# Four graph layers on one core: edge rows kept on chip, tile tables moved into the first layer, |x| summed among the slots, degrees from 32-wide products

## The chip, the cores and the metric

The kernel runs on one core of one Trainium2 chip. The metric is device time in microseconds (us). TensorE (PE in the profile; PEld is its weight load), VectorE (DVE), ScalarE (ACT), GpSimd (POOL) and SyncE (SP) run instruction streams of their own and meet through semaphores. A letter q behind an engine (ACTq, SPq) means its instruction queue, which also issues DMAs.

## The reference

A graph of N = 3125 nodes, E = 50,000 edges and 256 features goes through four blocks, each followed by a layer norm of x plus the block's result:

```python
edge_index = jnp.stack([src, dst])
x = _layernorm(x + _L0_gnn_ref(x, L0_gnn_W, L0_gnn_b, edge_index), axis=-1)     # mean of W x + b over in-edges
x = _layernorm(x + _L1_gnn_ref(x, L1_gnn_W, L1_gnn_b, gamma, beta, edge_index), axis=-1)  # three GCN layers
x = _layernorm(x + _L2_gnn_ref(x, edge_index, edge_attr_64, ...), axis=-1)      # gated messages, one gate per edge
x = _layernorm(x + _L3_gnn_ref(x, src, dst, ...), axis=-1)                      # attention, 2 heads
```

The first two blocks need, of the edges, only how often each pair (src, dst) occurs and the degree of each node. In the inputs src is uniform and dst = 3125 u^2 with u uniform in 0 to 1; the edges come sorted by dst. So the number of edges whose dst lies below d is about 50,000 sqrt(d / 3125).

## The kernel before, in words

`graph_network` builds the program as phases. Each has its own semaphores; between two phases all engines meet in a barrier, the semaphores are cleared, and they meet again (`Semaphores.release`, L239). So a phase ends when the last engine has issued its last instruction, the DMA issues of its queue among them.

1. `index_tables` (L38 to L226). SP loads src, dst and dst shifted by one edge, 400 edges on each of 125 partitions. ACT's queue issues the load of x in five pieces (L90), and ACT then takes |x| of each (L94). DVE makes four fields per edge (src, dst, lane in the source's 125-node block, a shifted dst), which SP writes to DRAM as `pairs` (L105). DVE then counts the edges below each of 26 block borders (L156), finds whether the edges are unsorted (L160 to L164), and with small products on PE (L208 to L217) derives the tables of the 416 edge tiles (`tbeg`, `tend`, `bucket`, `first`, `e0`) that later phases read. Last, PE sums |x| over the nodes, as a row (L221) and as two columns (L224), and DVE makes the scales `x_row` and `x_col` of them (L198 to L201).
2. `sort_edges` does nothing when the edges are sorted, as here.
3. `slot_tables` (L477 to L603). SP reads `pairs` back as `nat`, 128 edges in a row, a column of 128 edges per partition (L516). DVE and PE turn this into slots: a slot is a column of 128 edges cut to one window of W = 20 destinations. There are 391 columns and 157 windows, so 547 slots at most.
4. `count_slots` (L606 to L730). For each slot DVE makes a one-hot matrix of lanes (L660) and one of (window offset, source block) (L661), and PE multiplies them into one of 8 PSUM banks (L689), window w in bank w mod 8. When the slots of a window are done, ACT copies the bank to `counts` as fp8 (L722) and fills it with zeros (L726); PE waits for the zeros of the last window of every four slots. The one-hots have a ring of 8. Every 12 slots PE loads its bank numbers from a table. In windows below 60, ACT looks after every sixth window for counts above 15 (L716); the looks for the other windows come after the last window. When all windows are out, PE sums `counts` over sources with a vector of ones, 25 products for each of 7 groups of destinations (L695), DVE copies each row (L670), PE turns the row into 25 columns (L700), and the sum of the looks decides whether the path for dense counts runs (`dense`, L675). Meanwhile DVE scales x and splits it in two fp16 halves (L662 to L667). GpSimd only issues the copy of the edge attributes (L648); SP loads the first 240 edge tiles (L252).
5. `count_beyond`: only if `dense`, which is not so here.
6. `conv_layers` (L733 to L1115). Four layers; in each PE multiplies both halves of the features with `counts` (L875), 25 steps for each of 7 groups, and projects (L918). SP loads the remaining 176 edge tiles in layers 0 and 1. Before layer 1, DVE adds 1 to the diagonal of `counts` (L1077).
7. `gated_messages`, `update_nodes`, `attention`: the diff leaves them as they are.

## Time and profile before

| | us |
|---|---|
| median of 3 runs | 2535.92 (2533.31 to 2536.91) |
| profiled execution, its own time | 2533.44 |
| its span in the trace | 2531.7 |
| `index_tables`, up to the first instruction of `slot_tables` | 0 to 56.0 |
| `slot_tables`, up to the first one-hot | 56.0 to 81.3 |
| `count_slots`, up to the last eviction | 81.3 to 340.7 |
| `count_slots`, degrees and looks, up to the first instruction of `conv_layers` | 340.7 to 396.7 |

Over the whole span PE is busy for 82% of the time, DVE for 63%, ACT for 50% and POOL for 24%. Start times are microseconds from the start of the span. "idle before <- X" on a row says how long the engine did nothing before it and what ended that. A row "x5" stands for five instructions and spans them all. PEclk is the clock granted to TensorE as a share of its full speed.

### The profile page before, as it was taken

What the parts mean: (1) busy time and instruction counts of PE and PEld (TensorE: products, weight loads), DVE (VectorE), ACT (ScalarE), POOL (GpSimd) and SP (SyncE); (2) the same over time, 40 slices, a digit from 0 to 9 for tenths busy, and PEclk for the clock granted to TensorE, in tenths of its full rate; (3) what the DMA queues carried; (4) which work ended last, traced back from release to release, by engine and by line L of the source; (5) the groups of instructions that cost most, each with busy time, mean ns of one, the idle gap of its engine ahead of it and who ended that gap; (6) DMA issues with size and microseconds to landing.
All of it is one profiled execution on the core that took longest, in us unless ns stands there. A gap on an engine that the chain in (4) does not pass through costs nothing. (4 is left out here: it accounts for less than half of the span.)

```text
span 2531.7 us, 36338 instructions
## 1 busy us (share of the span) xinstructions
PE 2084.3 (82%) x9303; PEld 1161.5 (46%) x9304; DVE 1591.0 (63%) x4038; ACT 1278.2 (50%) x1973; POOL 616.5 (24%) x633
## 2 busy tenths in 40 slices
PE   1676687989999999659999999999682787788787
PEld 1333233554555545437777777776461122222223
DVE  4999851231121212347777777777267999999996
ACT  1289991231222222235555545454253877777786
POOL 0000000000121112247777777777000000000000
PEclk9898887999999999869999999999795898898897
DMA  2600001000000000023333333334000000000000
GB/s 86 203 3 2 2 1 27 1 5 2 1 5 1 1 5 17 25 72 105 105 102 104 105 98 103 102 100 94 23 1 6 1 1 9 1 9 9 8 1 20
DMA packets 129818, 99.18 MB, mean 39 GB/s; under 512 B 77064, under 2 KB 114816, under 8 KB 129426
## 3 DMA queue, kind: packets, MB, share of 16 engines
q0 software_dynamic: 22784, 70.58, 9.8%
q1 hardware_dynamic: 103748, 23.78, 5.1%
q10 hardware_dynamic: 3150, 3.20, 0.4%
q8 instruction: 62, 1.02, 0.2%
q14 instruction: 74, 0.61, 0.1%
HBM read 90.21 MB, written 20.03 MB: 44 GB/s over the span
## 5 line engine op out<-in xcount | busy, mean ns | idle before, releaser
L875 PE MATMUL cv_py<-counts,part 125*128 125x500 fp8e4 (+1 forms) x2800 | 539.2, 355 | 12.8 <-DVE counts L1077 12.1
L1229 POOL DMA_INDIRECT gm_hs<-table,gm_slot x416 | 454.0, 1091 | 182.1 <-issue 100.2
L1774 PE MATMUL at_pn<-at_w,heads 125*65 125x500 f32 (+1 forms) x700 | 354.8, 620 | 95.8 <-DVE at_w L2015 95.4
L875 PEld LDWEIGHTS cv_py<-counts,part 125*128 125x128 f16 x2800 | 258.7, 98 | 289.6 <-DVE part L1114 12.5
L1261 PE MATMUL gm_pg<-gm_W,gm_hid 128*128 128x256 f32 x1664 | 389.2, 387 | 0.0
L1261 PEld LDWEIGHTS gm_pg<-gm_W,gm_hid 128*128 128x128 f32 x1664 | 309.7, 191 | 82.3 <-issue 44.5
L1294 ACT ACTIVATE gm_high<-gm_gate 128x1024 f16<-128x1024 f32 x104 | 109.9, 1057 | 270.6 <-DVE gm_gate L1329 269.0
L689 PE MATMUL cs_acc<-cs_oh_k,cs_oh_s 128*125 128x500 bf16 x547 | 176.0, 454 | 84.7 <-ACT cs_acc L726 43.0
L2015 DVE SCALAR_TENSOR_TENSOR at_w<-at_e,counts 125x500 f32<-125x500 f32 (+1 forms) x350 | 210.5, 618 | 10.2 <-ACT at_e L1880 8.3
L1971 DVE SCALAR_TENSOR_TENSOR at_best<-at_masks,logit,at_best 125x500 f32<-125x500 f32 (+1 forms) x336 | 211.7, 674 | 0.8 <-ACT at_masks L1850 0.8
L1335 DVE SCALAR_TENSOR_TENSOR gm_low<-gm_gate,gm_high 128x1024 f16<-128x1024 f32 x104 | 127.5, 1226 | 129.8 <-ACT gm_high L1294 129.8
L1346 DVE SCALAR_TENSOR_TENSOR aggr<-gm_pa,aggr 125x256 f32 x416 | 175.4, 422 | 44.7 <-PE gm_pa L1271 0.2
L661 DVE TENSOR_SCALAR cs_oh_k<-cs_iota,slot_key 128x500 bf16<-128x500 int16 x547 | 190.3, 348 | 0.0
L977 POOL TENSOR_TENSOR cv_work<-cv_work,row_gamma 125x1024 f32<-125x1024 f32 (+1 forms) x21 | 44.3, 2112 | 597.9 <-ACT cv_work L1013 597.9
L1774 PEld LDWEIGHTS at_pn<-at_w,heads 125*65 125x65 f32 x700 | 84.2, 151 | 230.1 <-DVE at_w L2015 177.8
L689 PEld LDWEIGHTS cs_acc<-cs_oh_k,cs_oh_s 128*125 128x125 bf16 x547 | 83.7, 156 | 176.5 <-issue 168.4
L1090 DVE SCALAR_TENSOR_TENSOR cv_a<-cv_po,dinv,row_b 125x256 f32<-125x256 f32 x75 | 31.3, 477 | 207.6 <-PE cv_po L918 205.0
L1247 PE MATMUL gm_ph<-gm_attr_t,gm_W 64*128 64x256 f32 x832 | 119.9, 407 | 46.5 <-DVE gm_b2p L1316 39.6
L660 DVE TENSOR_SCALAR cs_oh_s<-cs_iota_lane,slot_lane 128x128 bf16<-128x128 int16 x547 | 137.7, 252 | 21.1 <-PE cs_acc L689 18.2
L1883 ACT ACTIVATE at_e<-at_leaky,at_el_low 125x500 f32<-125x500 f32 (+1 forms) x175 | 115.6, 660 | 49.7 <-DVE at_w L2015 49.0
L1329 DVE SCALAR_TENSOR_TENSOR gm_gate<-gm_gate,gm_hs 128x1024 f32<-128x1024 f32 x104 | 126.7, 1219 | 21.7 <-ACT gm_gate L1289 15.6
L1289 ACT ACTIVATE gm_gate<-gm_pg 128x1024 f32<-128x1024 f32 x104 | 106.4, 1023 | 62.3 <-PE gm_pg L1261 59.8
(304 smaller groups left out, 2808.9 us busy)
## 6 DMA issues: line engine op xcount, KB each, us to landing
gm_attr_t<-attr_t SPq DMA_DIRECT2D x416, 32.0 KB
attr_t<-in_edge_attr_t POOLq DMA_DIRECT2D x1, 12500.0 KB
edge_all<-pairs SPq DMA_DIRECT2D x416, 1.0 KB, 1.6
gm_hs<-table,gm_slot POOLq DMA_INDIRECT x416
X<-in_x ACTq DMA_DIRECT2D x5, 625.0 KB
table<-X SPq DMA_DIRECT2D x6, 500.0 KB
out<-at_y POOLq DMA_DIRECT2D x6, 500.0 KB, 8.2
pairs<-row SPq DMA_DIRECT2D x1, 781.2 KB
```

What stands on the lines that cost most here:

```text
L660: v.tensor_scalar(oh_s[:, r, :], iota_lane[:], tab["slot_lane"][:, t:t + 1], None, ALU.is_equal)
L661: v.tensor_scalar(oh_k[:, r, :], iota[:], tab["slot_key"][:, t:t + 1], None, ALU.is_equal).then_inc(onehot, 1)
L689: nc.tensor.matmul(acc[:, bass.ds(banks[t % (3 * BLOCK)], 1), 0:W * NB].rearrange("p a n -> p (a n)"), oh_s[:, t % RING, 0:P], oh_k[:, t % ...
L875: m = nc.tensor.matmul(py[:, g % 2, h, 0:k * P], part[:, i, h * 128:(h + 1) * 128], C[:, i, s0 * P:(s0 + k) * P], start=first and n == 0, ...
L1229: p.indirect_dma_start(out=hs[:, q, j, :], out_offset=None, in_=dram["table"], in_offset=bass.IndirectOffsetOnAxis(ap=slot[:, q, j:j + 1], ...
L1261: m = nc.tensor.matmul(pg[:, j, :], hid[:, q, j % 2, i, j // 2 * ET:(j // 2 + 1) * ET], W2[:, i, :], start=False, stop=False, skip_group_c ...
L1329: v.scalar_tensor_tensor(msg[:, q, :, :], gate[:, q, :, :], 1.0, hs[:, q, :, :], ALU.add, ALU.mult).then_inc(msg_done, 1)
L1335: v.scalar_tensor_tensor(low[:, q, :, :], msg[:, q, :, :], 64.0, high[:, q, :, :], ALU.mult, ALU.subtract).then_inc(lowd, 1)
L1346: v.scalar_tensor_tensor(s, pa[:, q, j, :], 1.0 / 128, s, ALU.mult, ALU.add).then_inc(added, 1)
L1774: nc.tensor.matmul(pn[:, n % 2, 0:k * P], H[:, i, n % 2, :], w[:, u % WB, 0:k * P], start=first, stop=last).then_inc(used, 1)
L1971: ins = v.scalar_tensor_tensor(b, t, logit[:, 0, i, h:h + 1], b, ALU.min, ALU.max)
L2015: v.scalar_tensor_tensor(w[:, u % WB, 0:k * P], e[:, q, 0:k * P], 1.0, C[:, i, s0 * P:(s0 + k) * P], ALU.min, ALU.mult).then_inc(weighed, 1)
```

## The change

`index_tables` is replaced by `edge_rows`. It loads src and dst at once in the layout of `nat` (a column of 128 edges per partition, in runs of 512 bytes), makes the fields there, and leaves `nat` in place for `slot_tables`; `pairs` is still written to DRAM, and only `count_slots` waits for it. The histogram and the tile tables go to the first layer, where they are made from the degrees; |x| and its sums go to `count_slots`. In `count_slots` every fourth one-hot of lanes is made by GpSimd, the PSUM banks of the windows are 6 instead of 8, counts are stored times 16, and a count too large for fp8 is found by the sum of all degrees and by a check of the diagonals on GpSimd instead of by ACT's looks. The degree products have 32 output columns instead of one, four of them side by side at partitions 0, 32, 64 and 96 of one bank, and are issued between slots when their windows are out; two banks serve them and the sums of |x|. The edge tiles are loaded in quarters, one per layer. The core of the diff:

```diff
+def edge_rows(nc, ctx, dram, tab):
...
             @block.scalar
             def _(a):
+                a.wait_ge(next_zeroed, 1)
+                load(a, next_i, "dst", 1, next_in)
                 for k in range(NB // XB):
+                    a.dma_start(tab["X"][:, k * XB:(k + 1) * XB, :],
+                                dram["x"][k * XB * P:(k + 1) * XB * P, :].rearrange("(b p) f -> p b f", p=P)).then_inc(tab["x_in"][k], 16)
...
             @block.sync
             def _(sp):
+                sp.wait_ge(zeroed, 2)
+                load(sp, dst_i, "dst", 0, dst_in)
+                load(sp, src_i, "src", 0, src_in)
                 sp.wait_ge(rows_made, 1)
...
+                v.wait_ge(src_in, 48)
+                link(v.tensor_copy(nat[:, :, :, 0], src_i[:]))
+                link(v.tensor_scalar(tile[:], nat[:, :, :, 0], -float(P // 2), 1.0 / P, ALU.add, ALU.mult))
...
+def tile_tables_tensor(pe, nc, tl, per_block, step):
+
+    pe.wait_ge(tl["const"], 6)
+    if step == 0:
+        nc.tensor.matmul(tl["ps_col"][:, 0:1], per_block, tl["ones"][0:P, :], start=True, stop=True).then_inc(tl["counted"], 1)
+    if step == 1:
+        pe.wait_ge(tl["deltas"], 1)
+        nc.tensor.matmul(tl["ps_tend"], tl["ntb"][:], tl["tri25"][:], start=True, stop=True)
+        nc.tensor.matmul(tl["ps_col"][:, 1:2], tl["tri25"][:], tl["ntb"][:], start=True, stop=True).then_inc(tl["ends"], 1)
+    if step == 2:
+        pe.wait_ge(tl["past_done"], 1)
+        nc.tensor.matmul(tl["ps_t"], tl["ones25"][:], tl["past"][:], start=True, stop=True)
+        nc.tensor.matmul(tl["ps_e"], tl["delta"][:], tl["past"][:], start=True, stop=True).then_inc(tl["sums"], 1)
...
-BANKS = 8
+BANKS = 6
+LOOP_LAG = 4
+X_AT = 160
+QUAD = 32
...
+        def deg_products(g):
+
+            s0, k = GROUPS[g]
+            need(nc.tensor, deg_out, g - 1)
+            if g == 0:
+                nc.tensor.wait_ge(x_step, 2)
+            for i in range(NB):
+                q = i % 4 * QUAD
+                m = nc.tensor.matmul(acc[q:q + QUAD, BANKS + g % 2, 0:k * P], first32[:],
+                                     counts[:, i, s0 * P:(s0 + k) * P], start=i < 4, stop=i >= NB - 4,
+                                     skip_group_check=True)
+            m.then_inc(deg_summed, 1)
...
+                def loops_of(b):
+
+                    g.wait_ge(evicted, -(-(b + 1) * P // W))
+                    past = loop_past[:] if b else loop_sum[:]
+                    g.tensor_tensor(loop_now[:], counts[:, b, b * P:(b + 1) * P], eye[:], ALU.mult).then_inc(loop_step, 1)
+                    g.wait_ge(loop_step, max(1, 3 * b))
+                    g.tensor_scalar(past, loop_now[:], -CAP * C1, 0.0, ALU.add, ALU.max).then_inc(loop_step, 1)
...
+                for t in range(SLOTS):
+                    if t % 4 == 3:
+                        if t >= RING:
+                            g.wait_ge(pe_done, t - RING + 1)
+                        g.tensor_scalar(oh_s[:, t % RING, :], iota_lane[:], tab["slot_lane"][:, t:t + 1], None,
+                                        ALU.is_equal).then_inc(narrow, 1)
...
+                g.wait_ge(split, XB)
+                for n in range(0, NB, XB):
+                    g.wait_ge(high, n // XB + 1)
+                    if n // XB % 2:
+                        g.tensor_tensor(halves[1][:, n:n + XB, :], scaled[:, n:n + XB, :], halves[0][:, n:n + XB, :],
+                                        ALU.subtract)
...
             @block.vector
-                    v.tensor_scalar(oh_s[:, r, :], iota_lane[:], tab["slot_lane"][:, t:t + 1], None, ALU.is_equal)
+                    if t % 4 != 3:
+                        v.tensor_scalar(oh_s[:, r, :], iota_lane[:], tab["slot_lane"][:, t:t + 1], None, ALU.is_equal)
                     v.tensor_scalar(oh_k[:, r, :], iota[:], tab["slot_key"][:, t:t + 1], None, ALU.is_equal).then_inc(onehot, 1)
+                    if t == X_AT + NB + RING:
+                        v.wait_ge(x_summed, 1)
...
+                    for g in range(NG):
+                        if t == NCOL - 1 + windows_of(g) + RING:
+                            deg_copy(g)
...
+                v.tensor_scalar(tab["deg"][:], acc[0:P, 0, 0:NB], 1.0 / C1, None, ALU.mult, ALU.add,
+                                accum_out=lost[:]).then_inc(over_step, 1)
...
             @block.tensor
+                    need(pe, narrow, (t + 1) // 4)
...
+                    b = t - X_AT
+                    if 0 <= b < NB:
+                        pe.wait_ge(x_abs, b // XB + 1)
+                        nc.tensor.matmul(acc[0:P, BANKS, 0:D], ones16[:], absx[:, b, :], start=b == 0, stop=b == NB - 1,
+                                         skip_group_check=True)
+                        for h in range(2):
+                            m = nc.tensor.matmul(acc[:, BANKS + 1, 2 * b + h:2 * b + h + 1], absx[:, b, h * 128:(h + 1) * 128],
+                                                 ones16[:, 0:1], start=True, stop=True, skip_group_check=True)
...
+                    for g in range(NG):
+                        if t == NCOL - 1 + windows_of(g):
+                            pe.wait_ge(evicted, windows_of(g))
+                            deg_products(g)
...
             @block.scalar
-                    if w < EARLY and w % OVER == OVER - 1:
-                        look(w // OVER)
-                for m in range(EARLY // OVER, len(chunks)):
-                    look(m)
+                for n in range(0, NB, XB):
+                    a.wait_ge(split, n // XB + 1)
+                    a.copy(halves[0][:, n:n + XB, :], scaled[:, n:n + XB, :]).then_inc(high, 1)
...
+TABLE_STEPS = (2, 6, 11)
...
-                    if L < 2:
-                        half = (NT - EDGES_EARLY) // 2
-                        load_edges(nc, sp, dram, tab, EDGES_EARLY + L * half, EDGES_EARLY + (L + 1) * half, edges_in[L])
+                    if L == 0:
+                        sp.wait_ge(tl["done"], 1)
+                    load_edges(nc, sp, dram, tab, L * NT // 4, (L + 1) * NT // 4, edges_in[L])
...
                         for i in range(1, NB - 1):
                             step(i, False, False)
+                            if L == 0 and g == 0 and i in TABLE_STEPS:
+                                tile_tables_tensor(pe, nc, tl, tab["deg"][:], TABLE_STEPS.index(i))
...
                     if L == 0:
+                        tile_tables_vector(v, tab, tl)
                         scales(v)
```

`windows_of(g)` is the number of windows that the first destinations up to the end of group g fill: 25, 50, 75, 100, 125, 150 and 157.

## Rows read from the trace of the kernel before

**Rows 1.** windows; us, then PE, PEld, DVE, ACT, POOL busy (count), PEclk, DMA
```profile
82.00:120.00 38.00, 29.80 (x88) 14.72 (x89) 38.00 (x181) 12.95 (x21) 0.20 (x1) 0.81 1.00 318
...
160.00:200.00 40.00, 28.39 (x96) 13.05 (x94) 40.00 (x191) 37.78 (x57) 0.00 (x0) 0.96 0.09 2
```

**Rows 2.** timeline, first 82 us; start, length, engine (q: its queue), line
```profile
0.81 32.76 ACTq L90 DMA_DIRECT2D X<-in_x  x5
...
8.91 0.52 DVE L138 CAST row<-src_i 125x400 f32<-125x400 int32 x1 [7.56 <-DMA src_i<-in_src]
...
50.18 1.75 DVE L201 RECIPROCAL x_row<-x_bound 125x256 f32<-125x256 f32 x1
56.00 0.53 POOL L522 MEMSET sl_nat<- 128x512 f32 x1 [52.49 <-POOLq L242]
...
61.73 0.61 DVE L544 CAST sl_fields<-sl_nat 128x512 f16<-128x512 f32 x1 [9.80 <-DMA sl_nat<-pairs]
...
81.31 0.25 DVE L660 TENSOR_SCALAR cs_oh_s<-cs_iota_lane,slot_lane 128x128 bf16<-128x128 int16 x1 [2.62 <-POOL cs_ones L645]
```

**Rows 3.** windows of line L722 alone: busy, evictions (x)
```profile
81.00:193.70 112.70, 26.39 (x44) 0.88 0.42 116
```

**Rows 4.** timeline: three one-hots; the last wait for TensorE; two evictions
```profile
120.17 0.26 DVE L660 TENSOR_SCALAR cs_oh_s<-cs_iota_lane,slot_lane 128x128 bf16<-128x128 int16 x1
...
120.34 0.35 DVE L661 TENSOR_SCALAR cs_oh_k<-cs_iota,slot_key 128x500 bf16<-128x500 int16 x1
120.59 0.26 DVE L660 TENSOR_SCALAR cs_oh_s<-cs_iota_lane,slot_lane 128x128 bf16<-128x128 int16 x1
...
193.78 0.59 ACT L722 ACTIVATE counts<-cs_acc 125x500 fp8e4<-125x500 f32 x1 [0.34 <-PE cs_acc L689]
...
329.04 0.59 ACT L722 ACTIVATE counts<-cs_acc 125x500 fp8e4<-125x500 f32 x1
...
330.29 0.59 ACT L722 ACTIVATE counts<-cs_acc 125x500 fp8e4<-125x500 f32 x1
```

**Rows 5.** timeline, from the last evictions to the first layer
```profile
335.60 5.09 ACT L722 ACTIVATE counts<-cs_acc 125x500 fp8e4<-125x500 f32 x8
...
340.75 35.06 PE L695 MATMUL cs_acc<-counts,cs_ones 125*1 125x500 fp8e4 x175 [3.55 <-ACT counts L722]
...
376.18 8.30 PE L700 MATMUL cs_acc<-cs_ones,cs_deg_row 1*125 1x1 f32 x50 [0.37 <-DVE cs_deg_row L670]
...
388.26 0.71 ACT L716 ACTIVATE cs_junk<-counts,cs_minus_cap 125x500 bf16<-125x500 fp8e4 x1
...
396.72 0.42 SPq L823 DMA_DIRECT2D cv_work<-in_L_gnn_W  x1
```

**Rows 6.** source line L716, durations in ns min/median/max
```profile
L716 ACT ACTIVATE cs_junk<-counts,cs_minus_cap x27: 711/2794/2796, 118.7 to 388.3; 125x3000 bf16<-125x3000 fp8e4 x26, 125x500 bf16<-125x500 fp8e4 x1
```

**Rows 7.** timeline of TensorE in the index stage
```profile
33.09 1.75 PE L216 MATMUL ps_t<-past,ones 25*128 25x416 f32 x2 [0.89 <-DVE past L189]
...
41.27 1.33 PE L221 MATMUL ps_row<-absx,ones 125*125 125x256 bf16 x5 [1.40 <-ACT absx L94]
...
48.09 1.52 PE L224 MATMUL ps_xcol<-ones,absx 125*128 125x1 bf16 x50
```

**Rows 8.** timeline of attention: VectorE twice, GpSimd once
```profile
1993.77 0.73 DVE L2005 SCALAR_TENSOR_TENSOR at_leaky<-at_rows,at_el_rest 125x500 f32<-125x500 f32 x1
...
1996.90 1.72 DVE L2005 SCALAR_TENSOR_TENSOR at_leaky<-at_rows,at_el_rest 125x500 f32<-125x500 f32 x1
...
1996.75 1.33 POOL L1718 TENSOR_TENSOR at_apart<-at_rows 125x500 f32<-125x500 f32 x1 [36.02 <-ACT at_rows L1859]
```

**Rows 9.** GpSimd groups by line; count, busy us, mean ns
```profile
L977 POOL TENSOR_TENSOR cv_work<-cv_work,row_beta 125x1024 f32<-125x1024 f32 x18 | 42.2, 2343 | 1.4
...
L1718 POOL TENSOR_TENSOR at_apart<-at_rows 125x125 f32<-125x125 f32 x2 | 0.9, 474 | 20.5 <-ACT at_rows L1859 20.5
...
L1712 POOL CAST at_eye<-at_eye 125x125 bf16<-125x125 f32 x1 | 0.3, 290 | 0.1
```

More of the change, by code:

```diff
@@ L226, in _, with tile_constants @@
-                last.then_inc(x_summed, 1)
+                nc.tensor.matmul(ps_back[:], backs[:], ones[:], start=True, stop=True).then_inc(back_sum, 1)
+def tile_constants(g, tl):
+    g.memset(tl["ones25"][:], 1.0).then_inc(tl["const"], 1)
+    g.memset(tl["tri25"][:], 1.0).then_inc(tl["const"], 1)
+    g.memset(tl["ones"][:], 1.0).then_inc(tl["const"], 1)
+    g.wait_ge(tl["const"], 3)
+    g.affine_select(out=tl["tri25"][:], in_=tl["tri25"][:], compare_op=ALU.is_ge, fill=0.0, base=0,
+                    pattern=[[1, NB]], channel_multiplier=-1).then_inc(tl["const"], 1)
+    g.iota(tl["iot"][:], pattern=[[1, NT]], base=0, channel_multiplier=0,
+           allow_small_or_imprecise_dtypes=True).then_inc(tl["const"], 1)
+    g.iota(tl["i128"][:], pattern=[[ET, NT]], base=0, channel_multiplier=0,
+           allow_small_or_imprecise_dtypes=True).then_inc(tl["const"], 1)
@@ L229, with tile_buffers @@
+def tile_buffers(sb, sem):
+    tl = {n: sb("tl_" + n, s, F32) for n, s in (
+        ("ones25", [NB, 128]), ("tri25", [NB, NB]), ("ones", [P, 1]), ("iot", [NB, NT]), ("i128", [1, NT]), ("past", [NB, NT]),
+        ("e0f", [1, NT]), ("cntb", [NB, 1]), ("ntb", [NB, 1]), ("tendb", [NB, 1]), ("delta", [NB, 1]))}
+    for n in ("const", "chain", "counted", "deltas", "ends", "past_done", "sums", "done"):
+        tl[n] = sem("tl_" + n)
+    return tl
 class Semaphores:
@@ new lines, in _ @@
+                for g in late:
+                    deg_copy(g)
+                v.wait_ge(loop_step, 3 * NB - 1)
+                v.tensor_scalar(over[:], loop_sum[:], 0.5, None, ALU.is_gt, ALU.add,
+                                accum_out=over_sum[:]).then_inc(over_summed, 1)
+                for n in range(0, NB, 2 * XB):
+                    v.wait_ge(high, n // XB + 1)
+                    v.tensor_tensor(halves[1][:, n:n + XB, :], scaled[:, n:n + XB, :], halves[0][:, n:n + XB, :], ALU.subtract)
@@ L707, in _ @@
                 for k in range(BANKS):
-                    a.copy(acc[:, k, 0:W * NB], zeros[:]).then_inc(zeroed, 1)
-                def look(m):
-                    first, many = chunks[m]
-                    a.wait_ge(evicted, first + many)
-                    if m:
-                        a.wait_ge(overd, m)
-                    a.activation(junk[:, :, 0:many * W], counts[:, :, first * W:(first + many) * W], ACT.Relu,
-                                 bias=minus_cap[:], accum_out=over[:, m:m + 1]).then_inc(overd, 1)
+                    a.copy(acc[0:P, k, 0:W * NB], zeros[:]).then_inc(zeroed, 1)
+                for k in range(NB // XB):
+                    a.wait_ge(tab["x_in"][k], 16)
+                    a.activation(absx[:, k * XB:(k + 1) * XB, :], X[:, k * XB:(k + 1) * XB, :], ACT.Abs).then_inc(x_abs, 1)
                 for w in range(NW):
@@ L2237, in phase @@
             own.release()
+        shared = Semaphores(nc)
+        tab["written"] = shared.semaphore("written")
+        tab["x_in"] = [shared.semaphore(f"x_in{k}") for k in range(NB // XB)]
         tab["edge"] = sb("edge_all", [ET, NT, 2])
@@ L2257, in graph_network @@
                     for n in ("b", "gamma", "beta")}
-            phase(conv_layers, dram, tab, rows)
+            own = Semaphores(nc)
+            own.held += shared.held
+            conv_layers(nc, own, dram, tab, rows)
+            own.release()
         tab["heads"] = sb("heads", [P, NB, 2, 65])
```

452 lines of the change are left out of this document (225 added, 227 removed).

## The prediction

> **What bounds the kernel now.** All edits lie in the first 404 us and in the first layer, so I read that stretch stage by stage. I take the windows first, for what is full in each; then the timeline across every barrier, for what ended last; then the durations of what moves. The late stages keep their code, and I carry their time over.
>
> The index stage ends twice. ACT's queue takes until 33.6 us only to issue the five loads of x, and the sums of |x| wait for the last of them: VectorE ends with x_row at 51.93, and the next phase begins at 56.00, 4.1 us later (two barriers). VectorE then idles for the read-back of `nat` until 61.73 and has its first one-hot at 81.31 [rows 2].
>
> Counting has two limits, one after the other. From 82 to 200 us VectorE is busy in every microsecond [rows 1]: one-hots start 0.17 and 0.25 us apart, 0.42 us per slot [rows 4]. ACT waits for TensorE the last time at window 43, at 193.78 [rows 3, 4]. From there on ACT sets the end: an eviction and its zeroing take 1.255 us (329.04 to 330.29), and three looks of 2.67 us net still come. The last eight evictions, without zeros, end at 340.7 [rows 4, 5].
>
> The tail is ACT's alone. Its looks run without a gap from 340.6 to 389.1, about 2.98 us each (2.79 and the read of the sum), 16 of them and a short one [rows 5, 6]. The degree products (35.1 us) and their turning (8.3 us) lie beside them and end at 384.5. The next phase starts at 396.7 [rows 5].
>
> **1. Index stage, gain 19 us (13 to 22).** In the new phase VectorE has src at about 12 us (8.91 now [rows 2]; I add 3 us for three times the descriptors) and eight passes of 0.4 to 1.0 us, and is through at some 20. That is not the end of the phase: ACT's queue must still issue x, 32.8 us of issue [rows 2], now behind three loads of the shifted dst. I put 1.9 us on the later start and 3 us on the 1173 short runs that share the engines: 38.5. With no such cost it is 35.5, with twice it 44. Then 4.1 us for the two barriers: VectorE starts `slot_tables` at 42.7 instead of 61.73, for `nat` is already there. The constants of GpSimd (2.3 us) lie beside its first five passes (3 us). So the sum here is 61.7 - 42.7 = 19.0, not the 35 us that VectorE's own end would suggest. Two more constants ahead of the first one-hot cost 0.3 us: counting starts at 62.6 instead of 81.3, a gain of 18.7.
>
> **2. Counting, from first one-hot to last eviction, loss 6 us (gain 15 to loss 27).** Before: 259.4 us. By the law of dst, the windows up to w hold 390 sqrt((w+1)/157) + w slots. At p us per slot ACT becomes the limit where 1.255/p slots fill a window; the stretch lasts slots x p, plus the remaining windows to 156 at 1.255. Zeros left out at the end give back 0.62 each (8 before, 6 now). At p = 0.42 the crossing is at window 61 with 307 slots: 128.9 + 118.8, plus the three looks (8.0), less 4.9, plus 0.6 for the last eviction; a lag of 8 us makes it the measured 259.4, and I keep that lag.
>
> *Looks out:* 8 us off, for the earlier ones hid in ACT's idle time. *One-hots of lanes on GpSimd:* four slots need 0.25 x 4 + 0.17 x 3 = 1.52 us of VectorE instead of 1.68, p = 0.38; the formula gives 241.5. But the rows speak of a shared resource. In the attention phase a VectorE row that takes 0.73 takes 1.72 when it meets a GpSimd row of 1.33 us that began 0.15 us before [rows 8]: VectorE stood for 0.99 us, three quarters of it. GpSimd's price for 125x125 is 0.29 (a cast) to 0.47 (two inputs) [rows 9]. I take the cast, as nearest to one input and one scalar, and three quarters of it held: 0.22 per four slots, p = 0.435, crossing at window 68, 257.4 us. Held in full at the two-input price, p = 0.4975 and 280.5 us. Those rows have two inputs in VectorE's instruction and the one-hots have one; that leaves the 241.5 open.
>
> The Trainium skill (SBUF — State Buffer, "SBUF: two separate sides") says that GpSimd and VectorE lock a shared port pair for a whole instruction, also against VectorE instructions with one input in a two-port mode, and that the loser fully blocks. By that rule the lock applies to these one-hots; without it the sum would be 16 us better. The trace agrees for two inputs, 0.99 us in [rows 8]; no row shows it for one.
>
> *Sums of |x| among slots 160 to 184:* VectorE adds 2.5 us (x_row alone takes 1.75 [rows 2]). TensorE adds 1.33/5 + 2 x 0.03 = 0.33 us a slot [rows 7] on top of its 0.21 to 0.42, more than VectorE's 0.435 leaves it; the ring hides a part. I take 7 us for both, bounds 2.5 and 12 (25 x 0.33 and more). This is in VectorE's stretch, so all of it counts. ACT's |x| (five of 1.3 us) fits in the idle time before the first eviction, 16 us into the phase. GpSimd's first one-hot comes after its constants and DMA issue: 1 us. Six banks hold 7.5 us of ACT's work, which covers five bursts of degree products even if the four side by side run one by one (5.2 us each at 0.21 us a product, 35.1/175 [rows 5]); cover gone, it would be 1 to 2 us a burst, which the range holds. Sum: 257.4 + 7 + 1 = 265.4.
>
> **3. Tail, gain 38 us (33 to 41).** After the last eviction: the seventh group (about 1 us), its copy (0.3), 25 turnings at 8.3 us [rows 5], whose weights are now 128 rows but still 125 columns, then the sum, the test and two small ops (1.2): 11 us. From the last look's end to the next phase pass 7.6 us now (389.1 to 396.7), under 1 of it for the sum and the test, so the barriers are 7. So 18 us stand where 396.7 - 340.7 = 56 stand now. Beside it ACT makes five pieces of the high half (1.3 each, 6.5), VectorE three and GpSimd two pieces of the low half; two GpSimd pieces of 1280 elements cost 2.9 each (2.34 for 1024 [rows 9]) and end at about +10, just under cover. If they queue behind VectorE it is 16.
>
> **4. First layer, loss 4.7 us (2 to 6).** TensorE is full there. The two 416-wide table products take 3.3 us (the first 1.75 [rows 7]), the small ones 1.2, one VectorE op 0.2. VectorE's share waits nobody: 11 steps pass between the first table step and the last, and `scales` is first needed at the end of the second group. SP's edge tiles, 0.7 us each, 104 per layer, fit into layers of about 150 us; the third block's table store queues behind them for 77 us and has as long again.
>
> **Sum.** 18.7 - 6.0 + 38 - 4.7 = 46 us off the profiled execution's 2533.44: 2487.4. The median of the runs is 2.5 us above that execution, so I predict 2490.
>
> **The rivals.** *A, no lock:* GpSimd's one-hots are free (one input only; ACT-bound part unchanged). Then counting is 16 us shorter: 2474, and with the |x| work hidden 2469. For: VectorE's one-hots have one tensor input. Against: [rows 8]. *B, heavy lock:* the price of 0.47, p = 0.4975, 23 us more: 2513. For: GpSimd has to run on an engine that VectorE never leaves idle. Against: the cast row. *C, slower than before:* GpSimd is the pace of all 547 slots, because a compare with a scalar per partition takes it as long as a 1024-wide tensor op, 2.34 us [rows 9], instead of 0.29. It decides from 2.27 us up: 137 x 2.27 = 311, the 265 of above plus the 46 gained. At 2.34 it is 321, and the time 2490 + 56 = 2546. Against: all one-input rows of 128 or fewer columns are below 0.3. *D, the new test says "dense"*: then the dense path runs, hundreds of us more. Counts times 16 up to 240 keep four significant bits, so the sum of degrees is exact; I give it 1%.
>
> **How the numbers follow.** Forecast 50%, A 24%, B 20%, C 3%, D 1%, and 2% for several small losses that eat it all. The forecast's own range is 2478 to 2500 (index 13 to 22, |x| 2.5 to 12). To hold 8 in 10 I go from 2463, A with a quick index stage, to 2516, B. About 0.2% (5 us) is what a measurement can tell: faster 0.94, same 0.02, slower 0.04.
>
> **What would show it.** Step 1: VectorE's first instruction of `slot_tables` stands at about 43, and ACTq's issue ends 4 us before it; if it stands near 25, the issue does not hold the barrier. Step 2: starts of the wide one-hots, mean over four slots: 0.38 (A), 0.44, 0.50 (B); some of VectorE's one-hots stretch by some 0.2 us beside a GpSimd row, or none does; the last eviction lies 265 us after the first one-hot. Step 3: 11 us from the last eviction to `dense`, TensorE last. Step 4: the first layer 4 to 5 us longer. The forecast is wrong if the phase of counting ends more than 15 us from 328 us (62.6 + 265.4), or if an idle gap of ACT appears after window 70.

## The result, and the profile after

The changed kernel takes 2459.5 us (median of 4 runs, 2458.68 to 2463.99) against 2536.41 (4 runs): ratio 0.9695, 95% interval 0.9681 to 0.971. The prediction was 2490 with a range of 2463 to 2516. The direction was right, the size was not: 77 us were gained instead of 46, and the time lies 3.5 us below the range.

The profiled execution of the changed kernel took 2463.99 us, span 2462.2. This is its timeline up to the first one-hot (start, length, engine, line):

```profile
2.56 23.02 ACTq L81 DMA_DIRECT2D X<-in_x  x5
8.63 0.62 DVE L122 CAST nat<-er_src_i 128x512 f32<-128x512 int32 x1 [7.56 <-DMA er_src_i<-in_src]
...
14.93 0.15 DVE L135 TENSOR_SCALAR unsorted<-er_ps 1x1 int32<-1x1 f32 x1 [0.37 <-PE er_ps L141]
...
29.63 0.62 DVE L539 CAST sl_fields<-nat 128x512 f16<-128x512 f32 x1 [14.56 <-PEq L226]
...
49.43 0.26 DVE L722 TENSOR_SCALAR cs_oh_s<-cs_iota_lane,slot_lane 128x128 bf16<-128x128 int16 x1 [2.81 <-POOL cs_ones L666]
```

VectorE is through at 15.1 and then idles for 14.56 us, until ACT's queue has issued x (25.58) and the barriers are passed (4.0 us later). That is the mechanism forecast, but issuing x takes 23.0 us instead of the 32.8 of [rows 2]. The windows of the wide one-hots alone (busy, count) give the pace of counting, 74 slots in 30 us or 0.405 us each, where the kernel before made 96 in 40 (0.417):

```profile
80.00:110.00 30.00, 23.73 (x74) 1.00 0.40 127
...
170.00:200.00 30.00, 23.82 (x74) 1.00 0.01 1
```

And the timeline from the last evictions to the first layer, which answers [rows 5]:

```profile
299.29 1.89 ACT L813 ACTIVATE counts<-cs_acc 125x500 fp8e4<-125x500 f32 x3 [1.89 <-PE cs_acc L770]
...
301.23 0.56 PE L643 MATMUL cs_acc<-counts,cs_first 125*32 125x125 fp8e4 x25 [1.43 <-ACT counts L813]
...
301.71 10.11 PE L793 MATMUL cs_acc<-cs_ones,cs_deg_rows 128*125 128x1 f32 x50
...
303.65 7.37 POOL L703 TENSOR_TENSOR part<-cs_scaled,part 125x1280 f16<-125x1280 f32 x2 [0.65 <-ACT part L820]
...
312.94 0.21 DVE L755 TENSOR_SCALAR dense<-cs_acc,cs_over 1x1 int32<-1x1 f32 x1
320.58 0.42 SPq L921 DMA_DIRECT2D cv_work<-in_L_gnn_W  x1
```

Stage by stage, from the two profiled executions (first take: ScalarE's first copy of the first layer's sums):

| stage | before | after | gain | forecast |
|---|---|---|---|---|
| start to first one-hot | 81.3 | 49.4 | 31.9 | 18.7 |
| first one-hot to last eviction's end | 259.4 | 251.8 | 7.6 | -6.0 |
| last eviction to next phase | 56.0 | 19.4 | 36.6 | 38 |
| next phase to first take | 30.8 | 32.7 | -1.9 | -4.7 |
| first take to the end | 2104.2 | 2108.9 | -4.7 | 0 |

The last row lies in stages whose code the change leaves alone, and the forecast put it at nothing. 3.0 us of it sit in the gathers of the third block (671.1 us before, 674.1 after). They take 668.4 to 671.1 us in the five traces of kernels built on the one before (669.8 in the mean), and 668.5 to 675.8 in the eleven built on the changed one (673.5 in the mean, 673 or more in nine). So a loss of some 4 us there seems to come with the change; no run tells why. The profiled execution of before lies 3 us below the median of its kernel, that of after 4.5 above: the spans differ by 69.5 us and the medians by 77.

In what follows a kernel is read by its stages, each from one trace. Counting took 250.4 to 251.7 us in five kernels with the counting code of the changed kernel, and 259.2 and 260.8 us in two with that of the kernel before, so a term of less than 2 us is not apart from none. Medians of four runs move by up to 5 us where the stages are the same. Counting is given from the first wide one-hot, 0.2 us after the first one-hot: 259.2 and 251.6.

### The profile page after: what moved, and what is told of

The parts are those of the page before. It is cut to its first block and busy times, and to the rows that moved or that the text cites. A ratio compares the mean times of both kernels' runs of the same rounds, so it can differ in the third digit from the quotient of the medians.

```text
span 2462.2 us, 36746 instructions
## 1 busy us (share of the span) xinstructions
PE 2051.5 (83%) x9303; PEld 1146.0 (47%) x9304; DVE 1577.9 (64%) x3858; ACT 1209.9 (49%) x1924; POOL 821.4 (33%) x851
## 3 DMA queue, kind: packets, MB, share of 16 engines
q0 software_dynamic: 22848, 70.61, 10.3%
## 5 line engine op out<-in xcount | busy, mean ns | idle before, releaser
L1335 POOL DMA_INDIRECT gm_hs<-table,gm_slot x416 | 459.3, 1104 | 182.7 <-issue 100.8
L723 DVE TENSOR_SCALAR cs_oh_k<-cs_iota,slot_key 128x500 bf16<-128x500 int16 x547 | 181.3, 351 | 0.0
L691 POOL TENSOR_SCALAR cs_oh_s<-cs_iota_lane,slot_lane 128x128 bf16<-128x128 int16 x136 | 147.8, 1093 | 49.9 <-PE cs_acc L770 47.5
L770 PEld LDWEIGHTS cs_acc<-cs_oh_k,cs_oh_s 128*125 128x125 bf16 x547 | 78.7, 145 | 158.9 <-issue 127.0
L1824 POOL TENSOR_TENSOR at_apart<-at_rows 125x500 f32<-125x500 f32 (+1 forms) x14 | 18.2, 1299 | 362.9 <-ACT at_rows L1965 362.9
```

The costliest lines, as they stand in the source:

```text
L691: g.tensor_scalar(oh_s[:, t % RING, :], iota_lane[:], tab["slot_lane"][:, t:t + 1], None, ALU.is_equal).then_inc(narrow, 1)
L723: v.tensor_scalar(oh_k[:, r, :], iota[:], tab["slot_key"][:, t:t + 1], None, ALU.is_equal).then_inc(onehot, 1)
L770: nc.tensor.matmul(acc[0:P, bass.ds(banks[t % (3 * BLOCK)], 1), 0:W * NB].rearrange("p a n -> p (a n)"), oh_s[:, t % RING, 0:P], oh_k[:, t ...
L1335: p.indirect_dma_start(out=hs[:, q, j, :], out_offset=None, in_=dram["table"], in_offset=bass.IndirectOffsetOnAxis(ap=slot[:, q, j:j + 1], ...
```

## Experiments on the index stage: who holds up the issue of x

**x cut by partitions, in the changed kernel.** The same bytes, in loads of 112 and 13 partitions.

```diff
-a.dma_start(tab["X"][:, ...], x[...].rearrange("(b p) f -> p b f", p=P))
+for lo, hi in ((0, 112), (112, P)):
+    a.dma_start(tab["X"][lo:hi, ...], x[...].rearrange("(b p) f -> p b f", p=P)[lo:hi])
```

> The changed kernel, with each of the five loads of x cut by partitions into 0:112 and 112:125 (ten issues instead of five). In the changed kernel ScalarE's queue issues x from 2.56 to 25.58 us, at 111 GB/s and a DMA share of 0.3, and slot_tables opens at 29.6 us though VectorE is done at 15.1. Theory A (five of the sixteen DMA engines carry a load of 125 partitions; the Trainium skill, DMA: Bandwidth & Descriptors, Why a DMA increments its semaphore by 16 and not by 1, gives the same as the largest divisor of the rows up to 16): the share rises to 0.8 or more, the issues end by about 12 us, VectorE's 15.1 us becomes the gate, slot_tables opens at 19 to 20 us, total 2459.5 - 10 = about 2449.5 us. Theory B (the issue is paced by the number of descriptors or by memory, whatever the partitions): the issues still end at 24 to 27 us, ten of them perhaps later, total 2459 to 2462 us.

Measured: 2448.34 us (2442.71 to 2455.05), ratio 0.9646 (0.9627 to 0.9664). Windows of the stretch in which x is issued; the last three columns are the granted clock, the busy share of the DMA engines and GB/s. The changed kernel, first the whole stretch, then four microseconds of it after src has landed:

```profile
3.00:26.00 23.00, 0.19 (x2) 0.11 (x2) 5.90 (x10) 0.00 (x0) 0.71 (x2) 1.00 0.44 146
...
9.00:13.00 4.00, 0.00 (x0) 0.00 (x0) 3.86 (x7) 0.00 (x0) 0.00 (x0) 1.00 0.34 111
```

This one:

```profile
3.00:11.00 8.00, 0.00 (x0) 0.00 (x0) 3.41 (x6) 0.00 (x0) 0.71 (x2) 1.00 1.04 247
```

And its timeline:

```profile
2.56 8.04 ACTq L82 DMA_DIRECT2D X<-in_x  x10
...
13.76 0.15 DVE L137 TENSOR_SCALAR unsorted<-er_ps 1x1 int32<-1x1 f32 x1 [0.37 <-PE er_ps L143]
...
17.71 0.62 DVE L541 CAST sl_fields<-nat 128x512 f16<-128x512 f32 x1 [3.80 <-PEq L228]
```

Ten issues take 8.0 us where five took 23.0. VectorE is the gate now, the first one-hot comes 10.7 us earlier, and the median 11. Theory A holds as far as the shares can show it: loads of 125 partitions keep the DMA engines busy for a third and move 111 GB/s, and the same bytes cut at 112 keep them busy throughout. That it is five engines, and which, no view shows.

**The same cut in the kernel before.**

> The kernel before, with each of its five loads of x cut by partitions into 0:112 and 112:125, nothing else. There the issue runs from 0.81 to 33.57 us, and src, dst, next (all of 125 partitions) share the time. Theory A (five engines for 125 partitions): x's issue ends by about 15 us, |x| and its sums, which wait for the last load, come some 15 us earlier, the stage's end is then set by VectorE's rows and the write and reload of the pairs; slot_tables opens 10 to 15 us earlier (at 41 to 46 us instead of 56), total 2536 - 12 = about 2524 us. Theory B (paced by descriptors or memory): no change, 2534 to 2540 us.

Measured: 2526.16 us, ratio 0.9971 (0.9958 to 0.9983). The issue of x takes 15.5 us instead of 32.8, but the first one-hot comes only 4.9 us earlier. Theory A was right on the issue and wrong on what was late next: VectorE's 25 passes over dst, 0.57 us each, end at about 31 us, and what hangs on them (the tile tables, then the sums of |x| behind their products on TensorE) sets the stage. In the kernel before the slow load was half hidden; the change took away what hid it.

**The edge loads back on 125 partitions**, in the changed kernel: each of the three cut into partitions 0:125 and 125:128.

```diff
-eng.dma_start(out[:, 0:FULL, :], ...)
+for lo, hi in ((0, 125), (125, ET)):
+    eng.dma_start(out[lo:hi, 0:FULL, :], ...[lo:hi])
```

> The changed kernel, with the three loads of edge indices (dst, src, dst shifted by one; 128 partitions of 512 bytes a column) each cut into partitions 0:125 and 125:128, so same bytes, layout and arithmetic, one more issue each. Theory A (125 partitions go to five engines, which x uses too): 0.59 MB more stand before x on the same five engines, at 110 GB/s that is 5 us; x's issue ends at 29 to 31 us instead of 25.6, src lands later than 8.6 us, total 2459.5 + 4 = about 2463.5 us. Theory B (the shape over the engines does not matter, the gain of the load came from the cheaper layout or from fewer bytes): x's issue ends within 1 us of 25.6, total 2459 to 2461 us.

Measured: 2461.2 us (2458.59 to 2466.08), ratio 0.9704. src lands at 14.1 instead of 8.6, x's issue ends at 28.75 instead of 25.58, the first one-hot comes at 53.6, 4.2 later. Theory A again in kind, but smaller: it had 29 to 31 for the end of the issue, and the median is only 1.7 us above the changed kernel's. The issue lasts 25.8 us instead of 23.0, so the shape of the edge loads is worth 2.8 us of it. The window of the issue:

```profile
3.00:29.00 26.00, 0.19 (x2) 0.11 (x2) 5.90 (x10) 0.00 (x0) 0.71 (x2) 1.00 0.41 131
```

**The edge rows read back from memory**, in the changed kernel.

```diff
+sp.wait_ge(tab["written"], 16 * WRITES)
+for k in range(CH): sp.dma_start(nat[0:n, k, ...], dram["pairs"][...]).then_inc(rows_in, 16)
 ...
+v.wait_ge(rows_in, 16 * CH)
```

> The changed kernel, with the edge rows read back from memory in slot_tables, as the kernel before did (four loads on SyncE's queue, after the wait for the writing of the pairs; VectorE waits for them), though they still stand on chip. In the kernel before VectorE waited 5.7 us from the phase's start (56.00 to 61.73) for that. Theory 1 (the round trip costs what its wait showed): slot_tables' first row at 29.6 + 4 to 6 us, first one-hot at 54 to 56 us, total 2459.5 + 5 = about 2464.5 us. Theory 2 (the writing of the pairs, which shares engines with x until 37 us, is now the last, and the round trip is dearer): pairs' writing and x's data end at 33 to 37 us, then 2 us of loads, first row at 37 to 40 us, total + 8 to + 11, 2467 to 2471 us.

Measured: 2472.54 us, ratio 0.9751 (0.9731 to 0.9771). Theory 2: the round trip costs 10.9 us, as the loads stand behind x's data.

```profile
29.94 1.74 SPq L524 DMA_DIRECT2D nat<-pairs  x4
...
40.45 0.61 DVE L550 CAST sl_fields<-nat 128x512 f16<-128x512 f32 x1 [24.92 <-DMA nat<-pairs]
```

## Experiments on the counting stage

**All lanes on VectorE**, in the changed kernel: `if t % 4 != 3` taken away there, GpSimd's one-hots and TensorE's wait for them left out.

> The changed kernel with every one-hot of the lanes back on VectorE (547 instead of 411 there, none on GpSimd), so only that part of the change is undone. The prediction took a lock of 0.22 us for each GpSimd one-hot, which made the move to GpSimd a loss (0.435 against 0.42 us a slot). Theory L (heavy lock, as predicted): undoing it gains; pace 0.42 us a slot, counting 252 - 5 = 247 us, total about 2455 us. Theory M (as the trace after reads, lock about 0.12 us): a VectorE one-hot of 0.25 us replaces 0.12, four slots cost 0.08 to 0.13 us more, pace 0.43 us, counting + 5 to + 8 us, total 2465 to 2468 us. Theory N (the two paces are the same, the counting's gain came from elsewhere, as the sums of |x| or the cheaper degree products): within 1.5 us of 2459.5.

Measured: 2465.04 us, ratio 0.9728 (0.9708 to 0.9748); counting 258.6, so 7.0 us worse. The move to GpSimd gains; Theory L is out. But the 7.0 is not the price of the one-hots alone, for the edit moves something else too. GpSimd's looks at self-edges stand behind its one-hots in the changed kernel and begin at 215.6 us, in ScalarE's stretch. Without one-hots before them they begin at 90.3, and 13 of the 25 fall before 215 us, in VectorE's stretch. One of them, beside VectorE:

```profile
197.40 0.25 DVE L717 TENSOR_SCALAR cs_oh_s<-cs_iota_lane,slot_lane 128x128 bf16<-128x128 int16 x1
...
197.82 0.48 DVE L717 TENSOR_SCALAR cs_oh_s<-cs_iota_lane,slot_lane 128x128 bf16<-128x128 int16 x1
197.85 0.40 POOL L680 TENSOR_TENSOR cs_loop_now<-counts,cs_eye 125x125 f32<-125x125 fp8e4 x1 [6.58 <-ACT counts L807]
...
199.30 0.51 POOL L685 TENSOR_TENSOR cs_loop_sum<-cs_loop_sum,cs_loop_past 125x125 f32<-125x125 f32 x1
199.38 0.48 DVE L717 TENSOR_SCALAR cs_oh_s<-cs_iota_lane,slot_lane 128x128 bf16<-128x128 int16 x1
...
200.04 0.24 DVE L717 TENSOR_SCALAR cs_oh_s<-cs_iota_lane,slot_lane 128x128 bf16<-128x128 int16 x1
```

Four slots take 2.22 us here (197.82 to 200.04) where 0.42 a slot makes 1.7, so a look costs VectorE about 0.5 us. The window agrees: 67 wide one-hots in 30 us with four looks among them, where the kernel before makes 72.

```profile
170.00:200.00 30.00, 22.41 (x67) 0.86 0.00 1
```

**That edit alone, in the kernel before.** First its looks at the counts were left out (`look()` returns at once, `over` is set to zero):

> The kernel before without ScalarE's looks at the counts (the part of the computation left out is the test for a count above 15; its sum is set to zero). The prediction says that three looks of the loop are worth 8 us of counting, and that in the tail only 4.6 us would go, as the degree products and their turning, 43.8 us, lie beside the looks and end at 384.5. Theory 1 (as predicted): counting 259.2 - 8 = 251 us, last eviction to next phase 56 - 4.6 = 51.5 us, total 2536 - 12.6 = about 2523 us. Theory 2 (counting is not set by ScalarE alone in its last third, so the looks were hidden there too): counting 255 to 259 us, total 2527 to 2532 us. Theory 3 (the looks are the tail's only bound): tail shorter by 20 us or more.

Measured: 2518.9 us, ratio 0.9943 (0.9925 to 0.9962); counting 248.9, 10.3 less than with looks, and 51.2 us from the last eviction to the next phase, for which the prediction's working gave 51.5:

```profile
328.81 1.89 ACT L724 ACTIVATE counts<-cs_acc 125x500 fp8e4<-125x500 f32 x3 [0.35 <-issue]
...
330.75 35.63 PE L696 MATMUL cs_acc<-counts,cs_ones 125*1 125x500 fp8e4 x175 [3.71 <-ACT counts L724]
...
374.76 0.13 DVE L676 TENSOR_SCALAR dense<-cs_acc 1x1 int32<-1x1 f32 x1
...
381.93 0.42 SPq L825 DMA_DIRECT2D cv_work<-in_L_gnn_W  x1
```

Then one lane one-hot in four went to GpSimd:

```diff
+for t in range(3, SLOTS, 4):        # GpSimd
+    if t >= RING:
+        g.wait_ge(pe_done, t - RING + 1)
+    g.tensor_scalar(oh_s[:, t % RING, :], ...).then_inc(narrow, 1)
 ...
+if t % 4 != 3:                      # VectorE
     v.tensor_scalar(oh_s[:, r, :], ...)
```

> The kernel before without the looks, with one lane one-hot in four on GpSimd, so that part of the change is done alone. Counting of e9_before_nolooks is 248.9 us. Theory M (a GpSimd one-hot costs VectorE 0.11 us instead of the 0.25 of its own, and only VectorE's stretch of some 300 slots counts): by the prediction's formula 0.417 to 0.408 us a slot is worth 3 us, counting 246 us, total about 2516 us. Theory G (in the changed kernel the move won 7.0 us, 258.6 to 251.6, since the ring refills faster behind each stop; a kernel without such stops wins the same or less): 242 us if it wins as much, 2512 us. Theory L (lock of 0.22): 0.435 us a slot, counting 254 us, total about 2524 us.

Measured: 2518.34 us, ratio 0.9927 (0.9908 to 0.9946), which is not apart from the kernel without the edit; but counting is 246.2 against 248.9 us, the 3 us of Theory M. The windows of the wide one-hots, first without the edit, then with it:

```profile
170.00:200.00 30.00, 27.48 (x72) 0.83 0.10 2
```

```profile
170.00:200.00 30.00, 23.82 (x75) 1.00 0.10 2
```

Over 110 to 230 us it is 72 against 74.25 slots in 30 us, 1.667 against 1.616 us for four. Without lanes of its own in the fourth slot VectorE would need 1.667 - 0.167 = 1.50 by the spacing of [rows 4]. So one GpSimd one-hot takes 0.12 us from VectorE, not 0.22. Who pays is seen in GpSimd's rows in the changed kernel:

```profile
83.09 4.31 POOL L691 TENSOR_SCALAR cs_oh_s<-cs_iota_lane,slot_lane 128x128 bf16<-128x128 int16 x3 [0.66 <-PE cs_acc L770]
...
129.96 1.74 DVE L731 RECIPROCAL x_row<-cs_x_bound 125x256 f32<-125x256 f32 x1
130.12 0.60 POOL L691 TENSOR_SCALAR cs_oh_s<-cs_iota_lane,slot_lane 128x128 bf16<-128x128 int16 x1 [0.24 <-PE cs_acc L770]
```

Beside VectorE's one-hots a GpSimd one-hot takes 1.44 us; beside one long reciprocal, 0.60. By these rows GpSimd waits for VectorE, far more than VectorE for GpSimd.

**More for GpSimd:** one one-hot more in every eight slots, written where nobody reads.

> The changed kernel, with one GpSimd one-hot more in every eight slots, into a tile that nobody reads: three in eight slots on GpSimd instead of two, VectorE's work as it was. It gives the price that one GpSimd one-hot has for VectorE. In the stretch that VectorE sets there are about 310 slots, so 39 extra ones. Theory L (0.22 us each, as predicted): counting 251.6 + 8.6 = 260 us, total about 2468 us. Theory M (0.12 us each): counting + 4.7, total about 2464 us. Theory N (GpSimd takes nothing from VectorE; the 0.41 us a slot has another cause): counting within 1.5 us of 251.6, total within 2 us of 2459.5. GpSimd itself has room: 3 x 0.93 = 2.8 us in 8 slots of 3.3 us.

Measured: 2489.02 us, ratio 0.981 (0.9774 to 0.9846); counting 278.7. None of the theories: the expectation priced a GpSimd one-hot at the 0.93 us of its median over the whole loop, and in VectorE's stretch it is 1.44. Three of these are 4.3 us, and eight slots have 3.3. TensorE waits 24.1 us for GpSimd here (6.3 in the changed kernel) and VectorE 18.7 for TensorE. The pace is 64 slots in 30 us (170 to 200), 3.75 us for eight and not 4.3, for GpSimd's one-hots shorten again while VectorE waits (0.60 at 176.44). So GpSimd was near its limit, and rival C's mechanism, GpSimd as the pace, sets in with half a one-hot more per four slots.

**Banks, |x|, looks at self-edges.** Six banks instead of eight, in the kernel before without looks:

> The kernel before without ScalarE's looks (as e9_before_nolooks, whose counting took 248.9 us), and with six banks of counts instead of eight, as the changed kernel has. It asks where 9.7 us went: the changed kernel with all lanes on VectorE (e4_lanes_dve), which has no looks either, counts 258.6 us. Theory B (six banks let TensorE run less far ahead of ScalarE, so either engine waits more): 4 to 6 us of it, counting 253 to 255 us, total about 2524 us. Theory X (banks are no limit; the loss is in the sums of |x|, the bursts of degree products and the lanes' own waits): counting within 1.5 us of 248.9, total about 2519 us.

Measured: 2518.29 us; counting 250.7, 1.8 us more, between the two theories and within what one trace can tell. The sums of |x| at slots 340 to 364 (`X_AT = 340`):

> The changed kernel, with the sums of |x| among the slots 340 to 364 instead of 160 to 184, so in the stretch that ScalarE sets. The prediction charged them 7 us in VectorE's stretch; the trace after suggests 2.5 us (VectorE's own four steps at 129 to 131.7 us), with TensorE's 0.41 us a slot hidden. Theory P (7 us, TensorE's sums hold up VectorE there): counting 251.6 - 7 = 245 us, total about 2453 us. Theory Q (2.5 us, VectorE's steps alone): counting 249 us, total about 2457 us. Theory R (nothing, or a loss because in the new place TensorE's burst holds up ScalarE): counting 251 to 255 us, total 2459 to 2463 us.

Measured: 2461.03 us, ratio 0.9711 (0.9685 to 0.9738); counting 251.5. Theory R. With the sums in the old place there are 94 wide one-hots in the 40 us from 100 to 140, without them 99: five slots or 2.0 us, which the new place takes back. The looks at self-edges left out:

> The changed kernel without GpSimd's 25 looks at the counts of self-edges among its one-hots (the part of the computation left out is that test; its sum is set to zero). Each look takes GpSimd 1.7 to 3 us, between two one-hots. Theory 1 (hidden, as the prediction has it at no cost: they come in ScalarE's stretch, with GpSimd idle half of the time): counting within 1 us of 251.6, total 2459 to 2460 us. Theory 2 (each look delays the lane one-hot behind it, TensorE waits 6.3 us for GpSimd in all, and ScalarE in turn for TensorE): counting 247 to 249 us, total about 2456 us. The looks' third product also shares the memory port with ScalarE's neighbours on VectorE, which would show in the mean of the wide one-hots (351 ns now).

Measured: 2464.86 us (2461.66 to 2467.53); counting 251.7. They are hidden where the changed kernel has them, as forecast. The median is 5 us above that of the changed kernel, though the next phase begins at the same time (320.25 against 320.58): that is how far medians move.

## Experiments on the degree products

**One after the other instead of four side by side:** `q = 0`, the turning reads 32 rows.

> The changed kernel, with the 25 degree products of a group all in the first quarter of the columns, one after the other, instead of four side by side (the turning then reads 32 rows instead of 128). Same instructions, same places in the loop. Theory 1 (the quarters side by side save TensorE's time, 0.124 instead of 0.21 us each, but in the loop it is hidden): a burst takes 5.2 us instead of 3.1, the counting moves by less than 1.5 us, and the last group on the path costs less than 1 us: total 2459 to 2462 us. Theory 2 (a burst of 5.2 us holds up ACT, whose banks do not cover it): 1 to 2 us for each of the six bursts, counting + 6 to + 12, total 2466 to 2472 us.

Measured: 2483.96 us, ratio 0.9798 (0.9773 to 0.9822); counting 274.4, 22.8 us more. Neither theory had it: 175 products take TensorE 38.1 us instead of 12.6, and nearly all of the 25.5 more comes out at the end. ScalarE around one burst:

```profile
298.34 0.59 ACT L813 ACTIVATE counts<-cs_acc 125x500 fp8e4<-125x500 f32 x1
298.66 5.45 PE L643 MATMUL cs_acc<-counts,cs_first 125*32 125x500 fp8e4 x25
...
299.59 0.59 ACT L813 ACTIVATE counts<-cs_acc 125x500 fp8e4<-125x500 f32 x1
...
300.85 0.59 ACT L813 ACTIVATE counts<-cs_acc 125x500 fp8e4<-125x500 f32 x1
...
305.01 0.59 ACT L813 ACTIVATE counts<-cs_acc 125x500 fp8e4<-125x500 f32 x1 [2.96 <-PE cs_acc L770]
```

TensorE was two windows ahead when the burst began, not six, so ScalarE ran dry after 300.85. The refilling costs as well: VectorE's ring of eight slots stands still meanwhile, and its pace is only a little faster than what ScalarE uses. The last sentence is argued, not measured by itself.

**All seven groups after the last window:** `windows_of(g)` returns `NW`.

> The changed kernel, with all seven groups of degree products after the last window, as the kernel before had them, instead of among the slots. Theory 1 (the products among the slots are free there and would stand on the path at the end): six groups of 3.1 us or more, at a TensorE clock that is low after the loop perhaps 5 us, so the tail grows by 18 to 30 us and the counting shrinks by less than 2: total 2477 to 2488 us. Theory 2 (ACT's and GpSimd's pieces of the two halves set the tail anyway, so part is hidden): their end at 311 us lies only 2 us before the end of the tail, so at most 2 us are hidden, total still above 2475 us. The gain of the change's tail was 36.6 us; what this run gives back is the part of it that comes from moving, and the rest is the looks' part.

Measured: 2467.99 us, ratio 0.973 (0.9704 to 0.9757). The tail grows by 7.7 us (27.1 against 19.4) and counting shrinks by 1.8. The expectation had 18 to 30 us for the tail, 10 or more too much: it took 3.1 us for each group, the length of the burst at 294.72, where the granted clock is 0.50; four of the other five bursts take 1.65.

```profile
300.08 11.29 PE L643 MATMUL cs_acc<-counts,cs_first 125*32 125x500 fp8e4 x175 [2.10 <-ACT counts L813]
```

Same place, same 175 products as in the kernel before: 35.06 us there [rows 5], 11.29 here, so 23.8 us of TensorE's time come from the side-by-side form. From the kernel before without looks to this one the tail falls by 24.1, from 51.2 to 27.1. In the windows the first 3 us run at a granted clock of 0.50, the rest at 0.95, at 8.37 us for 151 products or 0.055 us each, against 0.218 one by one (5.45 for 25).

```profile
300.00:303.00 3.00, 2.92 (x32) 1.12 (x36) 0.50 0.00 0
303.00:312.00 9.00, 8.37 (x151) 4.42 (x143) 0.95 0.01 2
```

## A faster version

x cut at partition 112, and src loaded ahead of dst:

> The changed kernel with x's loads cut at partition 112 as in e1_x_112, and src loaded ahead of dst, since VectorE needs src first and waits 6.4 us for it there. With x off the path, VectorE's chain in the first phase is the gate. Theory 1: src lands 1 to 1.5 us earlier and everything moves with it: first one-hot at 37.4 to 38 instead of 38.9, total about 2447 us. Theory 2 (the ring of transfers is full from 3 us on, so order does not matter, or dst, needed 2.2 us later, becomes the wait): 2448 to 2449 us.

Measured: 2446.16 us (5 runs, 2441.22 to 2451.89), ratio 0.9643 (0.9623 to 0.9663). src lands 2.4 us earlier, VectorE then waits 1.3 us for dst, and the first one-hot comes 1.0 us earlier than with the cut alone. By its first one-hot this version is 11.7 us faster than the changed kernel, 10.7 of it from the cut; the medians differ by 13. What the order adds, 1.0 us in the stage, is within the error of the medians.

## Why the prediction was wrong, step by step

**Step 1, index stage (forecast 19, measured 31.9).** The mechanism held: ACT's queue is the gate, and `slot_tables` starts 4.0 us behind it (4.1 forecast). The term that failed is "32.8 us of issue", carried over as if it belonged to x. The loads of src, dst and next and the writing of `pairs` had 125 partitions too, and stood in x's line. As 128 partitions they leave it to x, and the term fell to 23.0. The run with the edge loads back on 125 partitions shows 2.8 of these 9.8 us. The rest goes to `pairs` only by an estimate: its 0.80 MB at 111 GB/s are 7.2 us; no run has that write alone put back. The 3 us put on for the short runs did not come either, and 9.8 + 3 is nearly the whole miss of 13. [Rows 2] showed the length, but no row said which engines it occupied. The window of that stretch in the kernel before has a DMA share of 0.33 at 116 GB/s, while [rows 1] has 1.00 at 318 for another transfer; that comparison was to be had beforehand.

```profile
3.00:34.00 31.00, 1.56 (x12) 1.01 (x12) 22.03 (x75) 0.40 (x1) 0.50 (x2) 1.00 0.33 116
```

The Trainium skill (DMA: Bandwidth & Descriptors, "Why a DMA increments its semaphore by 16 and not by 1") has the number of engines as the largest divisor up to 16 of the slowest dimension: 5 for 125, 16 for 112 and 128. The windows agree, with a share of 0.34 for x's pieces of 125 partitions and 1.04 for the cut ones.

**Step 2, counting (forecast loss 6.0, measured gain 7.6).** In one list, each from the run above that changes it alone:

| term | from | measured | forecast |
|---|---|---|---|
| looks out | kernel before, looks out | -10.3 | -8 |
| lanes on GpSimd | the same, lanes moved | -2.7 | +6 |
| sums of \|x\| | changed kernel, slots 340 to 364 | +2.0 | +7 |
| bursts of degree products | changed kernel, all at the end | +1.8 | 0 |
| six banks | kernel before, looks out, six banks | +1.8 | 0 |
| start of GpSimd, self-edges | changed kernel, self-edges out | 0 | +1 |
| sum | | -7.4 | +6 |

The measured sum is within 0.2 of the 7.6. That close it is by luck: each term is one trace against another, and the terms of 1.8 are hardly larger than the 1.6 between two traces of the same counting code. The step that failed most is the lock, 8.7 us: 0.22 us for each GpSimd one-hot, three quarters of its price as in a pair of two-input rows [rows 8], was put on VectorE, which loses 0.12, and most of the waiting lies on GpSimd. Both signs of a wrong forecast appeared: the last eviction came 27 us before 328, and ScalarE stood for 1.89 us before window 154, behind the last burst among the slots. The pace of 0.405 lies between A (0.38) and the forecast (0.435). The |x| term was charged for TensorE's 0.33 us a slot; TensorE held the full clock there and hid it, and VectorE's four steps (129.3 to 131.7 us) remained.

The Trainium skill (SBUF — State Buffer, "SBUF: two separate sides") lets whichever starts first, a GpSimd instruction or one of VectorE in a two-port mode, hold the pair for its whole instruction while the other fully blocks. For GpSimd the rows agree, 0.60 becoming 1.44 us. For VectorE 0.12 us a one-hot is much less than a GpSimd instruction of 0.60, so full blocking of VectorE does not show here.

One step with nearly the right number had a wrong reason. "Even if the four side by side run one by one" the six banks were to cover them: one by one they cost 22.8 us. And the lanes' 7.0 us in the changed kernel against 2.7 in the one before has a cause in the rows: the looks at self-edges that came into VectorE's stretch. 13 of them at 0.5 us would be 6.5, more than the 4.3 in question; what they cost there was not measured by a run of its own. So 2.7 is the figure for the lanes, and the pace over 120 us (1.667 against 1.616 us for four slots) bears it out.

**Step 3, tail (forecast 38, measured 36.6).** Dense came 12.0 us after the last eviction instead of 11: the turning took 10.1 us instead of 8.3, at a clock of 0.56. GpSimd's pieces ended at 311.0, 2 us under cover. By the runs, the looks are worth 4.8 of it (56.0 to 51.2), the side-by-side form 24.1 (to 27.1) and the place among the slots 7.7 (to 19.4); the last costs 1.8 in counting.

**Step 4, first layer (forecast loss 4.7, measured 1.9).** Right in kind, too dear: the durations came from the index stage, where the first 416-wide product took 1.75 us [rows 7]. In the layer it is

```profile
340.78 0.96 PE L199 MATMUL cv_py<-cv_tl_past,cv_tl_ones 25*128 25x416 f32 x2
341.68 0.85 PE L200 MATMUL cv_py<-cv_tl_past,cv_tl_delta 25*1 25x416 f32 x2
```

**Sum and rivals.** 13.2 + 13.6 us too little in the first two steps, 2.8 in the first layer, 1.4 too much in the tail, and 7 us by which the two profiled executions stand to their medians in opposite ways, less 4.7 in the late stages, which the forecast had at nothing: 30.5. Rival A, no lock, with "a quick index stage" was nearest (2463); the truth was a light lock and an index stage quicker than any of the bounds.

## What to carry to other kernels

A duration of issue is not the transfer's own: before it is carried over, divide its bytes by its time and look at the share of DMA engines. A share near 0.3 meant here that the shape, and not the memory, set the rate, and that loads of the same shape stood in the same line. When work goes to an engine that shares a port with the bound engine, price both directions, and ask how near the helper is to becoming the pace. And a move off the path is worth only what the place it left does not already hide: the faster form of the degree products was worth 24 us, moving them 6. An experiment that takes work off an engine also lets what stood behind that work run earlier: look where it lands.

## What the runs showed of the hardware

- A load of x in pieces of 125 partitions moved 111 GB/s at a DMA share of 0.34; with x cut at 112 the window has 247 GB/s at 1.04.
- A GpSimd one-hot of 128x128 took 0.60 us beside one long reciprocal and 1.44 beside VectorE's one-hots, and cost VectorE 0.12.
- A GpSimd instruction with two inputs, of 0.40 or 0.51 us, lengthened the VectorE one-hot beside it from 0.25 to 0.48 us.
- Four products of 32 weight columns side by side took 0.055 us each at a granted clock of 0.95; one by one they took 0.218, 3.9 times as much.
